# Batch 3's network laid out anew on four engines of a gating kernel

## The edit

Only the order of tasks in four engines' lists changes; most of the diff is rewrapping, left out here. On TensorE, image 7's variance V7 goes from behind the eighth total of batch 2 (T 2,7) to behind the sixth (T 2,5), its pixels X7 follow two totals earlier, and the first layer of batch 3, which stood behind the last total, is cut into 3, 2 and 2 chunks around the last two totals. The hidden units and one part of the second layer then stand ahead of batch 2's first spread. Fillers W between T 2,5 and the first layer go from 20 to 11. On ScalarE both squares of image 7's second half (Q 7,2 and Q 7,3) go ahead, of K6 and of U7, and the relu E3 and sigmoid Z3 each go ahead of a copy. On GpSimd the coefficients B6 go ahead of one add of batch 1. On VectorE the search of batch 3 begins behind four adds of batch 2 (before: six), and three adds (before: one) lie within it.

```diff
         # TensorE
-                 (T, 2, 4), (W, 4), (M, 7), (W, 3), (T, 2, 5), (W, 6), (T, 2, 6), (W, 6), (T, 2, 7), (V, 7),
-                 (W, 3), (T, 2, 8), (W, 3), (X, 7, 0, 3), (T, 2, 9), (X, 7, 3, 7), (W, 2), (T, 2, 10),
-                 (L1, 3, 0, 7), (SP, 2, 0, 3), (H, 3), (SP, 2, 3, 4), (L2, 3, 0, 1), (SP, 2, 4, 6),
-                 (L2, 3, 1, 2), (SP, 2, 6, 7), (L2, 3, 2, 3), (SP, 2, 7, 9), (L2, 3, 3, 4), (SP, 2, 9, 12),
-                 (T, 3, 0), (SP, 2, 12, 15), (T, 3, 1), (SP, 2, 15, 16), (T, 3, 2), (T, 3, 3), (T, 3, 4),
...
+                 (W, 3), (T, 2, 5), (W, 2), (V, 7), (W, 4), (T, 2, 6), (W, 1), (X, 7, 0, 4),
+                 (T, 2, 7), (X, 7, 4, 7), (W, 3), (T, 2, 8), (W, 1), (L1, 3, 0, 3), (T, 2, 9),
+                 (L1, 3, 3, 5), (T, 2, 10), (L1, 3, 5, 7), (H, 3), (L2, 3, 0, 1),
+                 (SP, 2, 0, 3), (L2, 3, 1, 2), (SP, 2, 3, 4), (L2, 3, 2, 3), (SP, 2, 4, 6),
+                 (L2, 3, 3, 4), (SP, 2, 6, 9), (T, 3, 0), (SP, 2, 9, 11), (T, 3, 1),
+                 (SP, 2, 11, 12), (T, 3, 2), (SP, 2, 12, 15), (T, 3, 3), (SP, 2, 15, 16),
...
         # ScalarE
-                 (G, 1, 15), (R, 7, 1), (K, 6), (Q, 7, 2, 3), (U, 7), (Q, 7, 3, 4), (V, 7), (K, 7), (A, 3),
-                 (G, 2, 2), (E, 3), (G, 2, 5), (G, 2, 7), (Z, 3), (G, 2, 10), (G, 2, 11), (D, 3, 0), (G, 2, 12),
...
+                 (G, 1, 15), (R, 7, 1), (Q, 7, 2, 3), (K, 6), (Q, 7, 3, 4), (U, 7), (V, 7),
+                 (K, 7), (A, 3), (E, 3), (G, 2, 2), (G, 2, 5), (Z, 3), (G, 2, 7), (G, 2, 10),
+                 (G, 2, 11), (D, 3, 0), (G, 2, 12), (G, 2, 13), (G, 2, 14), (G, 2, 15),
...
         # GpSimd
-                               (D, 2, 1), (A, 1, 10), (B, 6), (A, 1, 15), (B, 7), (A, 2, 2), (A, 2, 5),
...
+                               (B, 6), (A, 1, 10), (A, 1, 15), (B, 7),
...
         # VectorE
-                               (A, 2, 0), (A, 2, 1), (A, 2, 3), (A, 2, 4), (A, 2, 6), (A, 2, 8), (C, 3, 0),
-                               (A, 2, 9), (ND, 3, 0), (C, 3, 1), (ND, 3, 1), (C, 3, 2), (ND, 3, 2), (C, 3, 3),
...
+                               (A, 2, 3), (A, 2, 4), (C, 3, 0), (A, 2, 6),
+                               (ND, 3, 0), (C, 3, 1), (A, 2, 8), (ND, 3, 1),
+                               (C, 3, 2), (A, 2, 9), (ND, 3, 2), (C, 3, 3),
...
```

More of the change, by code:

```diff
@@ L288, in _ @@
             for task, *args in [(L, 0, 0), (L, 0, 1), (L, 1, 0), (L, 1, 1), (W1,), (WE,), (W2, 0, 0),
[L289 to L296, removed]
+                               (W2, 0, 1), (W2, 1, 1), (W2, 1, 0), (L, 2, 0),
+                               (L, 2, 1), (L, 3, 0), (L, 3, 1), (L, 4, 0),
+                               (L, 4, 1), (L, 5, 0), (L, 5, 1), (S, 0, 0, 2),
+                               (S, 0, 2, 4), (S, 0, 4, 6), (S, 0, 6, 8),
+                               (LA, 6, 0), (LA, 6, 1), (S, 1, 0, 2),
+                               (S, 1, 2, 4), (S, 1, 4, 6), (S, 1, 6, 8),
+                               (LA, 7, 0), (LA, 7, 1), (S, 2, 0, 2),
+                               (S, 2, 2, 4), (S, 2, 4, 6), (S, 2, 6, 8),
+                               (S, 3, 0, 4), (S, 3, 4, 8), (S, 4, 0, 1),
+                               (S, 4, 1, 4), (S, 4, 4, 8), (S, 5, 0, 4),
+                               (S, 5, 4, 8), (S, 6, 0, 1), (S, 6, 1, 2),
+                               (S, 6, 2, 4), (S, 6, 4, 6), (S, 6, 6, 8),
+                               (S, 7, 0, 2), (S, 7, 2, 4), (S, 7, 4, 6),
+                               (S, 7, 6, 7), (S, 7, 7, 8)]:
                 task(*args)
@@ L523, in _ @@
-                 (W, 3), (T, 2, 8), (W, 3), (X, 7, 0, 3), (T, 2, 9), (X, 7, 3, 7), (W, 2), (T, 2, 10),
-                 (L1, 3, 0, 7), (SP, 2, 0, 3), (H, 3), (SP, 2, 3, 4), (L2, 3, 0, 1), (SP, 2, 4, 6),
-                 (L2, 3, 1, 2), (SP, 2, 6, 7), (L2, 3, 2, 3), (SP, 2, 7, 9), (L2, 3, 3, 4), (SP, 2, 9, 12),
-                 (T, 3, 0), (SP, 2, 12, 15), (T, 3, 1), (SP, 2, 15, 16), (T, 3, 2), (T, 3, 3), (T, 3, 4),
-                 (T, 3, 5), (T, 3, 6), (T, 3, 7), (T, 3, 8), (T, 3, 9), (T, 3, 10), (SP, 3, 0, 16)])
+                 (S, 1, 1, 2), (W, 3), (X, 0, 0, 7), (W, 2), (S, 1, 2, 4), (W, 5), (M, 1),
@@ new lines, in _ @@
+                 (W, 7), (V, 1), (W, 5), (X, 1, 0, 7), (W, 2), (L1, 0, 0, 7), (W, 3), (H, 0),
+                 (W, 3), (L2, 0, 0, 4), (W, 5), (T, 0, 0), (S, 2, 0, 2), (T, 0, 1), (W, 1),
+                 (M0, 2), (T, 0, 2), (W, 5), (T, 0, 3), (S, 2, 2, 4), (T, 0, 4), (W, 4),
+                 (M, 2), (T, 0, 5), (W, 5), (T, 0, 6), (S, 3, 0, 2), (T, 0, 7), (W, 4),
+                 (M0, 3), (T, 0, 8), (W, 4), (T, 0, 9), (V, 2), (S, 3, 2, 3), (T, 0, 10),
+                 (S, 3, 3, 4), (W, 1), (X, 2, 0, 7), (W, 2), (SP, 0, 0, 3), (M, 3),
@@ new lines, in _ @@
+                 (S, 4, 0, 1), (SP, 0, 3, 6), (S, 4, 1, 2), (SP, 0, 6, 9), (S, 4, 2, 3),
+                 (SP, 0, 9, 10), (V, 3), (S, 4, 3, 4), (SP, 0, 10, 11), (M0, 4), (W, 1),
+                 (SP, 0, 11, 12), (X, 3, 0, 3), (SP, 0, 12, 13), (X, 3, 3, 7),
+                 (SP, 0, 13, 14), (W, 1), (SP, 0, 14, 15), (L1, 1, 0, 2), (SP, 0, 15, 16),
+                 (L1, 1, 2, 7), (M, 4), (S, 5, 0, 1), (H, 1), (S, 5, 1, 2), (L2, 1, 0, 4),
+                 (V, 4), (S, 5, 2, 3), (M0, 5), (T, 1, 0), (S, 5, 3, 4), (X, 4, 0, 3),
@@ new lines, in _ @@
+                 (T, 1, 1), (X, 4, 3, 7), (W, 2), (T, 1, 2), (W, 5), (M, 5), (T, 1, 3),
+                 (W, 5), (T, 1, 4), (W, 4), (S, 6, 0, 1), (T, 1, 5), (S, 6, 1, 2), (W, 1),
+                 (T, 1, 6), (W, 4), (V, 5), (W, 1), (T, 1, 7), (W, 1), (M0, 6), (W, 1),
+                 (T, 1, 8), (X, 5, 0, 7), (T, 1, 9), (S, 6, 2, 4), (T, 1, 10), (L1, 2, 0, 7),
+                 (SP, 1, 0, 3), (M, 6), (H, 2), (SP, 1, 3, 4), (L2, 2, 0, 1), (SP, 1, 4, 6),
+                 (L2, 2, 1, 2), (SP, 1, 6, 7), (L2, 2, 2, 3), (SP, 1, 7, 8), (L2, 2, 3, 4),
@@ new lines, in _ @@
+                 (SP, 1, 8, 10), (V, 6), (W, 2), (S, 7, 0, 1), (SP, 1, 10, 12), (T, 2, 0),
+                 (S, 7, 1, 2), (SP, 1, 12, 13), (W, 1), (T, 2, 1), (W, 1), (M0, 7), (W, 1),
+                 (SP, 1, 13, 15), (W, 2), (T, 2, 2), (S, 7, 2, 3), (SP, 1, 15, 16),
+                 (S, 7, 3, 4), (T, 2, 3), (X, 6, 0, 7), (W, 1), (T, 2, 4), (W, 4), (M, 7),
+                 (W, 3), (T, 2, 5), (W, 2), (V, 7), (W, 4), (T, 2, 6), (W, 1), (X, 7, 0, 4),
+                 (T, 2, 7), (X, 7, 4, 7), (W, 3), (T, 2, 8), (W, 1), (L1, 3, 0, 3), (T, 2, 9),
@@ L529, in _ @@
+                 (L1, 3, 3, 5), (T, 2, 10), (L1, 3, 5, 7), (H, 3), (L2, 3, 0, 1),
+                 (SP, 2, 0, 3), (L2, 3, 1, 2), (SP, 2, 3, 4), (L2, 3, 2, 3), (SP, 2, 4, 6),
+                 (L2, 3, 3, 4), (SP, 2, 6, 9), (T, 3, 0), (SP, 2, 9, 11), (T, 3, 1),
+                 (SP, 2, 11, 12), (T, 3, 2), (SP, 2, 12, 15), (T, 3, 3), (SP, 2, 15, 16),
+                 (T, 3, 4), (T, 3, 5), (T, 3, 6), (T, 3, 7), (T, 3, 8), (T, 3, 9), (T, 3, 10),
+                 (SP, 3, 0, 16)])
         @block.scalar
@@ L656, in _ @@
-                 (G, 2, 2), (E, 3), (G, 2, 5), (G, 2, 7), (Z, 3), (G, 2, 10), (G, 2, 11), (D, 3, 0), (G, 2, 12),
-                 (G, 2, 13), (G, 2, 14), (G, 2, 15), (D, 3, 1), (G, 3, 2), (G, 3, 5), (G, 3, 7), (G, 3, 10),
-                 (G, 3, 13), (G, 3, 15)])
+                 (A, 0), (E, 0), (Z, 0), (D, 0, 0), (D, 0, 1), (R, 2, 0), (U0, 2),
+                 (Q, 2, 0, 2), (R, 2, 1), (U, 2), (Q, 2, 2, 3), (R, 3, 0), (Q, 2, 3, 4),
+                 (U0, 3), (Q, 3, 0, 1), (V, 2), (Q, 3, 1, 2), (R, 3, 1), (K, 2), (G, 0, 2),
@@ new lines, in _ @@
+                 (U, 3), (Q, 3, 2, 3), (G, 0, 4), (Q, 3, 3, 4), (R, 4, 0), (V, 3), (R, 4, 1),
+                 (U0, 4), (Q, 4, 0, 1), (K, 3), (Q, 4, 1, 3), (A, 1), (U, 4), (E, 1),
+                 (Q, 4, 3, 4), (R, 5, 0), (Z, 1), (V, 4), (D, 1, 0), (U0, 5), (Q, 5, 0, 1),
+                 (R, 5, 1), (D, 1, 1), (K, 4), (Q, 5, 1, 2), (U, 5), (Q, 5, 2, 4), (R, 6, 0),
+                 (V, 5), (U0, 6), (Q, 6, 0, 2), (K, 5), (R, 6, 1), (Q, 6, 2, 3), (A, 2),
+                 (G, 1, 2), (U, 6), (E, 2), (Q, 6, 3, 4), (G, 1, 6), (Z, 2), (D, 2, 0),
@@ L660, in _ @@
+                 (V, 6), (G, 1, 7), (D, 2, 1), (R, 7, 0), (G, 1, 10), (U0, 7), (Q, 7, 0, 2),
+                 (G, 1, 15), (R, 7, 1), (Q, 7, 2, 3), (K, 6), (Q, 7, 3, 4), (U, 7), (V, 7),
+                 (K, 7), (A, 3), (E, 3), (G, 2, 2), (G, 2, 5), (Z, 3), (G, 2, 7), (G, 2, 10),
+                 (G, 2, 11), (D, 3, 0), (G, 2, 12), (G, 2, 13), (G, 2, 14), (G, 2, 15),
+                 (D, 3, 1), (G, 3, 2), (G, 3, 5), (G, 3, 7), (G, 3, 10), (G, 3, 13),
+                 (G, 3, 15)])
         @block.gpsimd
@@ L704, in _ @@
             for task, *args in [(B, 0), (B, 1), (D, 0, 0), (D, 0, 1), (B, 2), (A, 0, 2), (A, 0, 4), (B, 3),
-                               (B, 4), (D, 1, 0), (D, 1, 1), (B, 5), (A, 1, 2), (A, 1, 6), (D, 2, 0), (A, 1, 7),
-                               (D, 2, 1), (A, 1, 10), (B, 6), (A, 1, 15), (B, 7), (A, 2, 2), (A, 2, 5),
```

(15 more changed lines are left out.)

41 lines of the change are left out of this document (29 added, 12 removed).

## The program it belongs to

```python
def _L0_conv_ref(x, W1, W2):
    b, c, h, w = x.shape                                  # 64, 256, 56, 56
    y = jnp.mean(x, axis=1).reshape(b, h * w)
    y = jax.nn.relu(jnp.einsum('bi,oi->bo', y, W1))       # 3136 -> 196
    y = jax.nn.sigmoid(jnp.einsum('bh,oh->bo', y, W2))    # 196 -> 3136
    idx = jnp.argsort(jnp.abs(y), axis=1)[:, :REMOVED_NUM]   # the lower half, 1568
    y = y.at[rows, idx].set(0.0)
    return jnp.broadcast_to(y.reshape(b, 1, SPATIAL, SPATIAL), (b, PLANES, SPATIAL, SPATIAL))

x = x + _L0_conv_ref(_gn(x), W1, W2)                      # _gn: 32 groups, eps 1e-5
```

## The kernel as it stood

| | us |
|---|---|
| median of 3 runs | 191.49 (190.73 to 192.06) |
| profiled execution, its own time | 191.6 |
| its span (slowest core, 4; the eight: 182.0 to 189.8) | 189.8 |
| PE busy | 140.7 (74%) |
| DVE busy | 108.1 (57%) |
| ACT busy | 74.1 (39%) |
| POOL busy | 59.4 (31%) |
| moved by DMA | 56.80 MB, mean 299 GB/s |

### Its profile

One profiled execution on the slowest core, in us unless ns is written; L12 is line 12 of the kernel. 1 busy time (PEld: TensorE's weight loads), 2 busy tenths in 40 slices (PEclk: granted clock), 3 DMA queues, 4 the chain that ended last, 5 costly groups with the idle time before them and its releaser, 6 DMA issues.

```text
span 189.8 us, 3333 instructions; the slowest of 8 cores (182.0 to 189.8 us)
## 1 busy us (share of the span) xinstructions
PE 140.7 (74%) x1271; PEld 61.7 (33%) x1271; DVE 108.1 (57%) x280; ACT 74.1 (39%) x173; POOL 59.4 (31%) x60
## 2 busy tenths in 40 slices
PE   0069999997997999999979995979999731147200
PEld 0023455742332526436335521353464110011000
DVE  0069494004668589406456687844686877889400
ACT  2001212014869478569637554747002540013200
POOL 6000011003003262005001068640203889729910
PEclk9999999999999889798797899985978965555555
DMA  6999999999999999995999999999941688089996
GB/s 187 252 296 334 353 339 305 355 311 334 329 338 324 336 328 324 387 367 130 247 301 400 220 267 309 325 390 355 342 173 64 273 342 339 1 348 370 349 384 241
DMA packets 13432, 56.80 MB, mean 299 GB/s; under 512 B 1108, under 2 KB 2644, under 8 KB 13284
## 3 DMA queue, kind: packets, MB, share of 16 engines
...
q10 hardware_dynamic: 288, 0.29, 0.5%
...
## 4 chain that ended last, share of the span: by engine, by line
DMA 40%; PE 18%; SPq 15%; DVE 11%; POOL 5%; issue 3%; ACT 2%; POOLq 1%; ACTq 0%
DMA out<-xs 20%; DMA xs<-x 20%; SPq L249 11%; PE net_bank L488 4%; POOL xs L700 4%; DVE marks L774 4%; DVE xs L737 3%; PE stat_bank L381 3%; PE spread_ps L474 3%; PE net_bank L408 2%; PE sums_ps L332 2%; SPq L279 2%; PE net_bank L440 2%; PE count_bank L448 1%; SPq L259 1%
## 5 line engine op out<-in xcount | busy, mean ns | idle before, releaser
L488 PE MATMUL net_bank<-count_consts 128*128 128x512 f16 x145 | 42.6, 421 | 11.7 <-DMA count_consts<-count_table 11.1
L700 POOL TENSOR_TENSOR xs<-xs,gate_copy 128x784 f32<-128x784 f32 x22 | 40.4, 1853 | 31.4 <-ACT gate_copy L635 31.4
L737 DVE TENSOR_TENSOR xs<-xs,spread_ps 128x784 f32<-128x784 f32 x42 | 38.4, 967 | 8.0 <-PE spread_ps L474 7.7
L574 ACT ACTIVATE marks<-xs,small 128x1568 uint8<-128x1568 f32 x24 | 38.4, 1602 | 0.5
L774 DVE TENSOR_SCALAR_CACHE_REDUCE marks<-gates,count_consts 128x392 uint8<-128x392 f32 x40 | 24.8, 621 | 20.9 <-ACT gates L616 19.6
L332 PE MATMUL sums_ps<-xs,consts 128*32 128x392 f32 x256 | 28.9, 539 | 5.2 <-DMA xs<-x 4.9
L474 PE MATMUL spread_ps<-masks,count_consts 128*128 128x392 bf16 x64 | 20.7, 395 | 6.0 <-DVE xs L737 3.1
L488 PEld LDWEIGHTS net_bank<-count_consts 128*128 128x128 f16 x145 | 13.5, 109 | 28.6 <-DMA count_consts<-count_table 11.1
L748 DVE BATCH_NORM_STATS2 masks<-xs 128x6 f32<-128x392 f32 x32 | 15.2, 552 | 11.0 <-DMA count_consts<-count_table 11.0
L635 ACT COPY gate_copy<-spread_ps 128x392 f32<-128x392 f32 x22 | 10.4, 485 | 26.7 <-PE spread_ps L474 24.5
L779 DVE SCALAR_TENSOR_TENSOR count_consts<-count_bank,count_consts 128x16 int32<-128x16 f32 x40 | 7.0, 175 | 23.4 <-PE count_bank L448 23.4
...
## 6 DMA issues: line engine op xcount, KB each, us to landing
...
```

Source lines behind the costliest of these rows:

```text
L488: t.matmul(bank[:, :], before, before.unsqueeze(1).to_broadcast([P, 4, P]), start=True, stop=True)
L574: sc.activation(unread, xs[:, n % SLOTS, t2, h * CUT:(h + 1) * CUT], ACT.Square, bias=minus_shift[n % 2], accum_out=squares[n % 2][:, j:j ...
L700: nc.gpsimd.tensor_tensor(values, values, gate, ALU.add).then_inc(pool_added, 1)
L737: v.tensor_tensor(values, values, gate, ALU.add).then_inc(added, 1)
```

## Timing with the edit

New time over old: 1.0134, so slower.

The changed kernel takes 193.70 us (192.47 to 195.16, 4 runs) beside 191.54 us of the kernel before (190.73 to 192.06, 4 runs): the ratio is 1.0134, with a 95% interval of 1.0087 to 1.0180. So the change makes the kernel slower, by 0.6 to 1.3%; the medians lie 1.1 and 2.2 us apart. The ratios leave out runs in the chip's slower state and the medians do not, so a ratio can differ a little from the quotient of its two medians.

What follows compares the result with a forecast made beforehand. The end was taken as set by when image 5's last store can go, then by batch 3's search; that store going at 166.0 instead of 165.07, less 0.5 us idle DMA, gave about +0.4 us: 191.8 us, range 190.0 to 193.0.

Steps and rivals of the forecast that it cites:

- the sign: End of the kernel: moves by about +0.4 us, so slightly slower, near 191.8 or 191.9 us.
- the first spread comes only 0.6 us later: TensorE, batch 2: first matmul spreading the masked gates begins at 144.3 us, after waiting for the first layer's end at 143.75.
- the slip of the totals: Batch 2's search: first-layer chunks and image 7's variance and pixels overfill steps, so its mask is done 1.5 us later, at 143.7.
- The 0.62 us for one chunk of the first layer: TensorE, first layer of batch 3: one of seven chunks takes 4.34 / 7 = 0.62 us, against 1.32 for a search step.
- the second layer ends 1.4 us earlier, and the search of batch 3 begins as much earlier: Batch 3: second layer ends about 1.4 us earlier; its search begins near 149.1 us instead of 150.42.
- the two adds moved into the search cost it 1.0 us: Batch 3's search: a step with an add takes 1.84 us against 1.32, so two more adds give back 1.0 us.
- GpSimd's last four adds start 0.9 us later: GpSimd, batch 2: pieces 10 and 11 are spread behind adds in the search, so its last four adds start 0.9 us later.
- the store of image 5 sets the end: DMA: image 5's last store waits for GpSimd's last adds, goes at about 166.0 us instead of 165.07, and sets the end.
- The 0.5 us of idle DMA behind the store: DMA engines in 168 to 172, 0.88 full: some 0.5 us idle closes and comes off the delay.
- The rival named: GpSimd's adds hold their place, totals slip less, search ends 1.5 us earlier: 189.5 us; faster by over 1% given 0.18.

## Afterwards

### Why the prediction was right or wrong

The prediction said 191.8 us, with 190.0 to 193.0 as its range and a change within 1% as the likeliest outcome; measured were 193.7, beside 191.5 of the kernel before. A second measurement gave 1.1 us above the kernel before. The prediction had the sign, with +0.4 us, and missed the size by a factor of 3 to 5. Below, a "spread" is the first matmul that puts batch 2's masked gates on all partitions, and "mask 2" and "mask 3" are the moments at which the gates of batch 2 and of batch 3 are masked. Where a moment is given without another start it is counted from the sixth narrowing of batch 2's search, the last that the change leaves alone; times above 100 us are counted from the start of the span.

**The main cause.** TensorE's new list makes batch 2's first spread late, and up to the end nothing makes that good. On the slowest core the spread came at 11.9 before and at 13.9 after the change; from there mask 3 took 24.2 us in both kernels, and from mask 3 the end 21.9 and 22.1. These 2.0 us are nearly all of the 2.3 us between the two spans. At full clock the delay is smaller: 9.7 us in the old order, and 10.8 to 11.2 on the five cores that ran the new order at full clock (in two variants of the changed kernel with the same list on TensorE). The rest goes with the low clock. With three chunks of the first layer between batch 2's ninth and tenth total, that step of the search took 1.61 us at 2.4 GHz and 2.84 at 1.2 GHz; without them it took 1.33 and 1.34.

By the times, with only the variance and pixels moved, the kernel took as long as before (ratio 0.9999, 0.9966 to 1.0032), though at full clock that move alone puts the spread 0.7 us later. What makes the kernel slower lies in the rest of the change: the first layer between the totals, and the hidden units and one part of the second layer ahead of the spreads. Which of these weighs most, no run shows by itself.

**Wrong: the first spread comes only 0.6 us later.** This step failed first. The prediction put the slip of the totals, and with them of mask 2, at 1.5 us, and counted the 1.5 us for which the old spread waited behind mask 2 as slack that would take up most of it. The slip was 1.0 to 1.3 us at full clock, but 2.9 on the slowest core, whose clock was 0.59 from 138 to 144; its spread was 2.0 us later. And the wait existed because the first layer ran in part at a lowered clock (0.72 from 138 to 144); on cores at full clock the old spread follows mask 2 by 0.05 us, and nothing is there to be taken up. The 0.62 us for one chunk of the first layer came from the same slow stretch: all seven took 4.34 us there and 2.66 at full clock, 0.38 each. The granted clock in the stretch of the network, changed kernel and then kernel before, slowest core of each (us; busy us of PE, PEld, DVE, ACT, POOL; granted clock, DMA share, GB/s):

```profile
132.00:138.00 6.00, 5.50 (x36) 3.20 (x35) 2.84 (x12) 0.45 (x3) 1.06 (x3) 0.78 1.01 338
138.00:144.00 6.00, 5.62 (x61) 2.20 (x59) 3.80 (x14) 0.30 (x1) 0.00 (x0) 0.59 0.28 101
```

```profile
132.00:138.00 6.00, 5.79 (x39) 2.75 (x37) 3.73 (x15) 0.60 (x4) 1.06 (x3) 0.90 1.03 349
138.00:144.00 6.00, 6.00 (x71) 3.77 (x72) 3.89 (x12) 0.36 (x2) 0.00 (x0) 0.72 0.29 112
```

The low clock also lasted longer in the new order. Of the 40 cores profiled in it (the changed kernel twice and three variants of it), ten were at 1.2 GHz for some 7 us or more at a time in this stage, and these ten are the ones with the spread at 13.5 us or later. Of the 16 cores in the old order none was at 1.2 GHz for more than some 3 us at a time there, and none had the spread later than 12.1; with the variance and pixels early and nothing else it was three of eight cores, with the spread at 12.4 to 12.6. The metric is the slowest core. Why the clock stays low longer was not tested; one rival is that the new order has only 11 filler matmuls ahead of the first layer where the old one has 20 (15 with the variance and pixels early).

**Wrong: the second layer ends 1.4 us earlier, and the search of batch 3 begins as much earlier.** The search began 0.2 us earlier on the slowest cores (0.35 counted from the sixth narrowing), and 1.2 us in the median of the cores. The order did gain: the search begins 4.4 us behind the spread instead of 6.7. But on the slowest core the late spread took 2.0 of these 2.3 us back.

**Right in size: the two adds moved into the search cost it 1.0 us.** From its first count to the count of the ties the search took 14.9 us instead of 13.9. But this was no cost of the whole: with VectorE's list put back the changed kernel was not faster (ratio 1.0156), because TensorE's new list spreads the later pieces of batch 2 only behind the first total of search 3, and with the search starting later behind the spread, GpSimd's end and mask 3 each came 1.2 us later behind it, too.

**Too small: GpSimd's last four adds start 0.9 us later.** They started 2.2 us later (160.02 against 157.86). The prediction had the wait in the wrong place: it laid the delay to pieces 10 and 11, now spread behind adds in the search. But from GpSimd's first add of batch 2 to the start of the last four it is 12.9 us on that core, where it was 12.8. GpSimd's run from its first add to its last takes 20.0 to 20.3 us in both kernels, and it starts behind the first spread; so it moves as that spread moves.

**Missing: GpSimd's adds hold up the masking.** The prediction had GpSimd's end bound to the end through image 5's store alone. The masking operation of search 3 reads two tensors from SBUF and took 0.62 us before and 1.75 to 1.92 us on the eight cores after the change, each time to 0.4 us beyond GpSimd's add. Counted from the sixth narrowing, slowest core against slowest core: search 0.35 us earlier, two adds +1.04, masking +1.30, in sum +2.0 for mask 3 (38.1 against 36.1). Counted from the spread, the 2.3 us by which the search begins earlier go into these 1.0 and 1.3, which is why mask 3 lies 24.2 us behind the spread in both kernels. Two runs show this link by itself. With 1.64 us more work for GpSimd in the kernel before, the same operation went from 0.62 to 2.2 us, mask 3 came 1.55 us later behind the spread, and the kernel became 1.4% slower. With one add moved from GpSimd to VectorE in the changed kernel, the operation went back to 0.62 us and mask 3 came 0.8 us earlier behind the spread; the kernel stood at 1.0021 of before. The Trainium skill, in "SBUF — State Buffer", section "SBUF: two separate sides", says that a VectorE instruction with two SBUF inputs and a GpSimd instruction that reads SBUF exclude each other for a whole instruction, the one that starts first going first; by that rule, the trace agrees, down to one masking operation that began at 163.24, just behind the start of a GpSimd add at 163.18, and ended at 165.44, behind that add's end at 165.01.

**Wrong: the store of image 5 sets the end.** With that store reading finished data and waiting for none of GpSimd's adds of image 5, the kernel stood at 1.0066 of before, which its own 1.0134 and 1.0059 leave open, but each core still ended 21.9 to 22.6 us behind its mask 3, as in the changed kernel (21.8 to 22.8). The idle DMA time ahead of the store is real, and by these traces costs nothing, as the adds of batch 3 cannot start before the mask. The 0.5 us of idle DMA behind the store, which the prediction took off the sum because it would close, did not close: the share is 0.52 in 172 to 173.

**The rival named: GpSimd's adds keep their place, the search ends 1.5 us earlier, and the time is 189.5.** Its condition did not come about: GpSimd's adds came 2.2 us later. It would have had to ask for more, too: in the kernel before, the masking operation began 0.15 us ahead of GpSimd's end. The search and GpSimd were in balance to within that, so an earlier search could gain nothing without an earlier GpSimd.

What stays open is why the clock falls on one core and not on its neighbour in one execution, why it stays low longer in the new order, why the same change cost 1.3% on one occasion and 0.6% on another, and the part of the 1.4% with GpSimd late that lies above the trace's 1.55 us.
